# A four-layer graph network: scatter rounds of 4 columns instead of 8, and a pair table zeroed in rows of 2560 bytes on 125 partitions

## The chip, the core and the metric

The kernel runs on one core of one Trainium2 chip. The core has five engines with instruction streams of their own: TensorE (PE, matmuls; PEld is its weight load), VectorE (DVE), ScalarE (ACT), GpSimd (POOL) and SyncE (SP, which here only issues transfers). Sixteen DMA engines move data between the DRAM and the on-chip memory of 128 partitions. The metric is the time of one execution in microseconds (us); less is better.

## What is computed

Four graph layers follow each other on 3125 nodes with 256 features and 50000 edges; `dst` is sorted, `edge_weight` belongs to the edges. Cut to what matters:

```python
edge_index = jnp.stack([src, dst])
deg = jnp.maximum(segment_sum(ones, dst), 1.0)
h = relu(layernorm(x)); x = x + L0(h, src, dst, edge_weight, ...)   # sum of weighted neighbours, two dense layers with batch norm
h = relu(layernorm(x)); x = x + L1(h, edge_weight, ..., edge_index) # two weighted graph convolutions
h = relu(layernorm(x)); x = x + L2(h, deg ** -0.5, ...)             # one graph convolution, normalised by degree
h = relu(layernorm(x)); x = x + L3(h, edge_index, ...)              # two graph attention layers, 4 heads and 1 head
```

Every layer sums over the edges that end in a node. The kernel turns this into dense products: it builds once a table with one entry for each pair (destination, source), and multiplies with it in all layers.

## The kernel before

**The table.** `pairs` lies in DRAM: 25 blocks of 128 rows (125 nodes each, `Q = 125`), 3125 columns, two floats for each entry (sum of the weights, number of edges), 80.0 MB in all, 3.2 MB a block. It is made in three steps, each on engines of its own.

**Zeroing (SP).** 25 transfers `pairs<-R` (line 391), one for each block, at most four unfinished (`ZQ = 4`). Each copies a zeroed strip of R on 128 partitions to the table, in rows of 1000 bytes (`ZR = 25`, 250 floats, 3200 rows). Before transfer i, from the fifth on, SP waits until transfer i-4 has landed and then adds one to `zero_ok`: the count of blocks that may be written. After the 25 transfers come 26 small loads of weights (lines 394 to 406), and only then the loads of the table. SP works through its list in order.

**Matching (PE and DVE).** The edges are laid out in 400 columns of 125; 50 windows (`NSC`) of `SC = 8` columns. One scatter can't hold the same entry twice, and scatters in flight together must not meet at one entry. So for each window PE spreads the keys (line 673), DVE compares (`same`, line 1317, mask and count), PE sums the values of equal keys (`sums`, line 684), and DVE writes the merged values and keys (`merged`, lines 1333 to 1339). Of equal keys in a window one stays, the others go to a trash area behind the table.

**Scatter (POOL).** 400 indirect transfers (line 590), one for each column, add the 125 merged values to the table in DRAM. A round is one window of 8. The order in a round is columns 7, 1 to 6, 0: only column 0 can share a destination with column 7 of the round before, and so waits until that round has landed. At the start of a round POOL waits for `merged`, for `zero_ok` (by a register from `bneed`, for the first 16 rounds; from round 16 on, line 574, for all 25 blocks), for the round before the last, and by a register from `rwait` for the last round where destinations are long. `rounds_done` counts landed rounds.

**Layer 0 (PE).** 40 units (`PUNITS`): 8 groups of row blocks (`SIZES = 4,4,4,4,4,2,2,1`) by 5 parts. SP loads a unit of the table into one of two buffers (`pair_load`, line 421); the first unit of a group waits for `rounds_done` (line 415), each from the third on for PE's use of the unit before the last. PE multiplies it (line 711, into `l0_pe`) and transposes it (line 731); ACT stores the two transposed planes to DRAM as `wt_d` and `ct_d` (lines 1081 and 1084); DVE adds up (line 1426). Units come strictly in order. Behind the last unit the dense layers begin (line 632), and the rest of the kernel, which the change doesn't touch, follows.

Of the kernel before, what the change touches and what calls it, by code (L numbers as in the profile page):

```python
# [5 lines left out]
ALU = mybir.AluOpType  # L6
# [3 lines left out]
I32 = mybir.dt.int32  # L10
# [21 lines left out]
ZR = 25  # L32
KB = SC // 4
# [60 lines left out]
def gnn_stack(nc, x, src, dst, edge_weight, eps0, W01, b01, g01, be01, W02, b02, g02, be02,  # L94
              W11, b11, W12, b12, Wl1, bl1, root_idx, W2, b2, W31, as31, ad31, b31, gnw, gnb, gnms,
              W32, as32, ad32, b32, out):
    with ExitStack() as ctx:
# [111 lines left out]
        touch = B[:, S0 + 4 * ECC:S0 + 4 * ECC + 4 * NSC].rearrange("p (k t) -> p k t", k=4)  # L209
        landed = B[:, S0 + 4 * ECC + 4 * NSC:S0 + 4 * ECC + 5 * NSC]  # L210
        rwait = sb("rwait", [128, NSC], I32)
# [16 lines left out]
        bneedf = sb("bneedf", [128, NSC])  # L228
        bminf = sb("bminf", [128, NSC])
        tnum = sb("tnum", [128, NSC])  # L230
        rsel = PT[:, 0:len(PG) * NSC].rearrange("p (g t) -> p g t", g=len(PG))
        rneedf = sb("rneedf", [128, len(PG)])
        rneed = sb("rneed", [128, len(PG)], I32)
        later = sb("later", [128, 2, 2, SC])
        nlat = sb("nlat", [128, 2, SC])
        keyf = sb("keyf", [128, 2, SC])
        e1f, e2f = [Fb[0:Q, k * CW:k * CW + EC] for k in (4, 5)]
        bneed = sb("bneed", [128, NSC], I32)
# [119 lines left out]
        ORDER = [SC - 1] + list(range(1, SC - 1)) + [0]  # L358
# [13 lines left out]
        def _(sp):  # L372
# [9 lines left out]
            flat = pairs[0:TRASH, :].rearrange("(i p r c) t -> i p r (c t)", p=128, r=ZR, c=N // ZR)  # L382
            zero = R[:, 0:2 * N // ZR].unsqueeze(1).to_broadcast([128, ZR, 2 * N // ZR])
            sp.dma_start(pairs[TRASH:TRASH + 2 * SC * 128, :].rearrange("(p c) t -> p (c t)", p=128),
                         R[:, 0:4 * SC]).then_inc(S("zero_tail"), 16)
            for i in range(NB + ZQ):
                if i >= ZQ:
                    sp.wait_ge(S(f"zeroed{i % ZQ}"), 16 * (i // ZQ))
                    sp.sem_inc(S("zero_ok"), 1)
                if i < NB:  # L390
                    sp.dma_start(flat[i], zero).then_inc(S(f"zeroed{i % ZQ}"), 16)
            w_in = S("w_in")
# [14 lines left out]

            def pair_load(i):  # L410
                g, part = PUNITS[i]
                j0, nb = PG[g]
                if part == 0:
                    windows = sp.value_load(rneed[0:1, g:g + 1], min_val=1, max_val=NSC)
                    sp.wait_ge(S("rounds_done"), windows)
                    sp.sem_inc(S("pairs_begun"), 1)
                if i >= 2:
                    sp.wait_ge(S("l0_pe"), 4 * (i - 1))
                    sp.wait_ge(S("tr_pe"), PB * (i - 1))
                    sp.wait_ge(S("deg_done"), i - 1)  # L420
                sp.dma_start(PR[i % 2][:, 0:nb, :, :],
                             pair_rows[j0:j0 + nb, :, part * PW:(part + 1) * PW, :].rearrange("m p c t -> p m c t"))\
                    .then_inc(S(f"prow{i % 2}"), 16)

            sp.wait_ge(S("merged"), NSC)
            sp.wait_ge(S("rneed_made"), 1)
            for i in range(len(PUNITS)):
                pair_load(i)
# [115 lines left out]
        def _(pool):  # L544
# [13 lines left out]
            g.iota(tnum[0:1, :], pattern=[[1, NSC]], base=1, channel_multiplier=0,  # L558
                   allow_small_or_imprecise_dtypes=True).then_inc(S("pool_consts"), 1)
            g.iota(landed[0:1, :], pattern=[[16 * SC, NSC // 2], [0, 2]], base=0, channel_multiplier=0,  # L560
# [6 lines left out]
            for t in range(NSC):  # L567
                pool.wait_ge(S("merged"), t + 1)
                if t < NSC // 3:
                    blocks = pool.value_load(bneed[0:1, t:t + 1], min_val=1, max_val=NB)  # L570
                    pool.wait_ge(S("zero_ok"), blocks)
                    pool.sem_inc(S("rounds_begun"), 1)
                elif t == NSC // 3:
                    pool.wait_ge(S("zero_ok"), NB)
                if t >= 2:
                    pool.wait_ge(S(f"scattered{t % 2}"), 16 * SC * (t // 2))
                if t == 3:
                    pool.wait_ge(S("rwait_made"), 1)
                if 1 <= t < 3:
                    pool.wait_ge(S(f"scattered{(t - 1) % 2}"), 16 * SC * ((t + 1) // 2))  # L580
                elif t:
                    before = pool.value_load(rwait[0:1, t - 1:t], min_val=16 * SC, max_val=16 * SC * (NSC // 2))
                    pool.wait_ge(S(f"scattered{(t - 1) % 2}"), before)
                    pool.sem_inc(S("rounds_begun"), 1)
                for i in ORDER:
                    if i == ORDER[-1] and t:
                        pool.wait_ge(S(f"scattered{(t - 1) % 2}"), 16 * SC * ((t + 1) // 2))
                        pool.sem_inc(S("rounds_done"), 1)
                    c = t * SC + i
                    pool.indirect_dma_start(pairs, bass.IndirectOffsetOnAxis(ap=key_u[:, c:c + 1], axis=0),  # L590
                                            val[:, c, :], None, compute_op=ALU.add).then_inc(S(f"scattered{t % 2}"), 16)
            pool.wait_ge(S(f"scattered{(NSC - 1) % 2}"), 16 * SC * (NSC // 2))
            pool.sem_inc(S("rounds_done"), 1)
# [15 lines left out]
        def _(pe):  # L609
# [631 lines left out]
        def _(dve):  # L1241
# [4 lines left out]
            v_.memset(R[:, 0:2 * N // ZR], 0.0).then_inc(S("zero_made"), 1)  # L1246
# [31 lines left out]
            need = ps[0:1, 7, 0:ECC].rearrange("o (t i) -> o t i", t=NSC)  # L1278
            link(v_.tensor_reduce(out=bneedf[0:1, :], in_=need, axis=AX_X, op=ALU.max))
            ts(bneed[0:1, :], bneedf[0:1, :], 1.0, None, ALU.add).then_inc(S("need_made"), 1)  # L1280
# [646 lines left out]
```

## Time and profile before

| | |
|---|---|
| median of 3 runs | 4002.75 us (4000.36 to 4007.54) |
| the profiled execution: time, and span on the page | 4003.21 us, 4001.5 us |
| PE, DVE, POOL busy | 87%, 63%, 16% of the span |
| start of layer 0's first unit on PE | 446.7 us |
| first product behind layer 0 | 998.0 us |

The times in the rows count from the start of the span. The profiled execution took 1.7 us more than its span; these lie outside it. A queue name such as SPq stands for the instruction that issues a transfer on SP. "Idle before <- X" names what ended an engine's idle time; "issue" says that nothing the profile shows ended it.

### The profile page before, as it was taken

Reading aid. Unit: us, or ns where it says so; the run is one execution under the profiler, and the core shown is the slowest. Engines: PE = TensorE matmul, PEld = TensorE weight load, DVE = VectorE, ACT = ScalarE, POOL = GpSimd, SP = SyncE. Lnnn points to the kernel's source line nnn. Section 1 sums busy time; section 2 is a strip of 40 time slices with the busy share of each in tenths; the row PEclk is TensorE's granted clock in tenths of the full one; section 3 lists DMA queues with packets and bytes.
Section 4 is the critical chain, followed back from the end, with each engine's and each line's share of the span. In section 5 each row is a group of like instructions: output and inputs, shape, how many; then the busy total and the mean of one; then the engine's idle time right before and its main releaser. Section 6 shows DMA issues by size and latency. Waiting matters only on the chain. (4 is left out here: it accounts for less than half of the span.)

```text
span 4001.5 us, 34829 instructions
## 1 busy us (share of the span) xinstructions
PE 3501.2 (87%) x13268; PEld 2022.5 (51%) x13268; DVE 2502.1 (63%) x3523; ACT 835.9 (21%) x1097; POOL 650.6 (16%) x463
## 2 busy tenths in 40 slices
PE   6888599587899999989952999999999999975998
PEld 6887477475455455445441444444444444453444
DVE  9999133133501012143458988998998899856997
ACT  0010133232400000122300222222222223232222
POOL 2772688882000000000000000000000000011000
PEclk6555799798899999989965999999999999986999
DMA  9999899798143434412135222222222222275222
GB/s 195 205 204 217 221 301 299 188 271 198 64 142 124 135 125 133 130 42 68 54 113 185 67 62 89 71 81 73 79 89 65 90 80 82 69 251 177 67 66 67
DMA packets 311735, 524.03 MB, mean 131 GB/s; under 512 B 91521, under 2 KB 232727, under 8 KB 310039
## 3 DMA queue, kind: packets, MB, share of 16 engines
q1 hardware_dynamic: 197489, 441.37, 38.7%
q10 hardware_dynamic: 52480, 60.01, 5.2%
q0 software_dynamic: 61600, 20.44, 4.6%
q8 instruction: 105, 1.72, 0.2%
q14 instruction: 61, 0.50, 0.0%
HBM read 361.99 MB, written 159.75 MB: 130 GB/s over the span
## 5 line engine op out<-in xcount | busy, mean ns | idle before, releaser
L983 PE MATMUL ps<-R,B 125*128 125x500 f32 x2800 | 1093.6, 542 | 18.4 <-DVE R L1804 11.0
L983 PEld LDWEIGHTS ps<-R,B 125*128 125x128 f32 x2800 | 503.3, 190 | 588.7 <-issue 543.7
L590 POOL DMA_INDIRECT pairs<-w x400 | 620.5, 1551 | 304.5 <-issue 212.1
L828 PE MATMUL ps<-R,H 125*128 125x500 f32 (+1 forms) x1400 | 554.6, 553 | 35.0 <-DVE R L1577 21.7
L1181 ACT ACTIVATE R<-R,asc 125x1625 f32<-125x1625 f32 (+1 forms) x200 | 320.1, 1601 | 1075.3 <-DVE R L1791 1075.3
L598 POOL DMA_DIRECT2D B<-ct_d x50 | 27.1, 546 | 2701.5 <-PE ps L983 2566.6
L1804 DVE SCALAR_TENSOR_TENSOR R<-R 125x1625 f32<-125x1625 f32 (+1 forms) x250 | 445.1, 1780 | 0.0
L1791 DVE SCALAR_TENSOR_TENSOR R<-H,asc 125x1625 f32<-125x1625 f32 (+1 forms) x200 | 369.0, 1846 | 110.6 <-PE ps L990 85.5
L828 PEld LDWEIGHTS ps<-R,H 125*128 125x128 f32 x1400 | 259.0, 195 | 316.5 <-issue 313.8
L711 PE MATMUL ps<-R,H 125*128 125x375 f32 (+1 forms) x1000 | 307.1, 455 | 96.1 <-DMA R<-pairs 96.0
L1666 DVE SCALAR_TENSOR_TENSOR Fb<-R,asc,Fb 125x1625 f32<-125x1625 uint16 (+1 forms) x192 | 353.9, 1843 | 5.5 <-DVE Fb L1666 0.5
L983 PE MATMUL ps<-R,H 125*128 125x500 f32 (+1 forms) x700 | 274.6, 549 | 21.4 <-DVE R L1804 19.6
L711 PEld LDWEIGHTS ps<-R,H 125*128 125x128 f32 x1000 | 190.1, 198 | 172.6 <-issue 58.6
L1426 DVE TENSOR_TENSOR Fb<-Fb,ps 128x250 f32<-128x250 f32 (+1 forms) x140 | 67.4, 481 | 335.4 <-PE ps L711 272.5
L684 PE MATMUL ps<-Fb,R 125*125 125x4 bf16 x1800 | 234.7, 248 | 46.4 <-DVE R L1317 38.6
L828 PE MATMUL ps<-R,B 125*128 125x500 f32 (+1 forms) x700 | 266.8, 538 | 1.6 <-ACT R L1138 0.9
L684 PEld LDWEIGHTS ps<-Fb,R 125*125 125x125 bf16 x1800 | 224.3, 219 | 63.0 <-DVE R L1317 54.1
L731 PE MATMUL ps<-ident,R 125*125 125x125 f32 x1250 | 173.6, 288 | 44.9 <-ACT PT L1097 28.8
L983 PEld LDWEIGHTS ps<-R,H 125*128 125x128 f32 x700 | 126.3, 193 | 163.5 <-issue 131.2
L1317 DVE SCALAR_TENSOR_TENSOR R<-ps,Fb,R 125x500 bf16<-125x500 f32 (+3 forms) x400 | 205.7, 537 | 2.3 <-PE ps L673 2.3
L828 PEld LDWEIGHTS ps<-R,B 125*128 125x128 f32 x700 | 126.9, 190 | 140.6 <-issue 139.4
L731 PEld LDWEIGHTS ps<-ident,R 125*125 125x125 f32 x1250 | 164.3, 199 | 64.6 <-ACT PT L1097 32.9
(285 smaller groups left out, 2971.6 us busy)
## 6 DMA issues: line engine op xcount, KB each, us to landing
pairs<-R SPq DMA_DIRECT2D x25, 3125.0 KB, 42.3
R<-ct_d SPq DMA_DIRECT2D x175, 406.2 KB, 3.2
R<-ct_d SPq DMA_DIRECT2D x175, 375.0 KB, 3.1
R<-pairs SPq DMA_DIRECT2D x25, 2500.0 KB, 11.2
R<-wt_d SPq DMA_DIRECT2D x50, 812.5 KB, 4.4
R<-wt_d SPq DMA_DIRECT2D x50, 750.0 KB, 4.2
wt_d<-R ACTq DMA_DIRECT2D x13, 1250.0 KB, 9.9
wt_d<-B ACTq DMA_DIRECT2D x12, 1250.0 KB, 9.5
```

Source lines behind the costliest of these rows:

```text
L590: pool.indirect_dma_start(pairs, bass.IndirectOffsetOnAxis(ap=key_u[:, c:c + 1], axis=0), val[:, c, :], None, compute_op=ALU.add).then_inc ...
L684: last = mm(ps[0:Q, 4 + t % 2, c * 4:(c + 1) * 4], TW[c0][:, c * Q:(c + 1) * Q], vals[:, t * SC + c0, :], start=c0 == 0 and c == 0, stop=c ...
L711: last = mm(ps[:, n % 4, 0:w], H[0:Q, j0 + m, k * 128:(k + 1) * 128], PR[i % 2][0:Q, m, o:o + w, 0], start=m == 0, stop=m == nb - 1 and no ...
L731: last = tr(ps[0:Q, 4 + 2 * (n % 2) + t, m * Q:(m + 1) * Q], PR[i % 2][0:Q, m, b * Q:(b + 1) * Q, t], ident[0:Q, 0:Q])
L828: last = mm(ps[:, bank, at:at + w], rows[0:Q, j, f * 128:(f + 1) * 128], TL[q % TS][0:Q, o:o + w], start=j == 0 and at == 0, stop=j == NB ...
L983: last = mm(ps[:, bank, at:at + w], rows[0:Q, j, f * 128:(f + 1) * 128], TT[q % TR][0:Q, o:o + w], start=j == 0 and at == 0, stop=j == NB ...
L1181: a(t, t, ACT.Exp, bias=s2).then_inc(S("l3_exp"), 1)
L1317: last = stt(TW[c][:, b * CW + lo:(b + 1) * CW], ps[0:Q, (t % 2) * 2 + b, lo:CW], k, mask, ALU.is_equal, ALU.mult, accum_out=later[0:Q, t ...
L1426: tt(z, z, ps[:, n % 4, 0:w], ALU.add).then_inc(S("l0_ev"), 1)
L1666: stt(dst, t, score, dst, ALU.min, ALU.max).then_inc(S(name), 1)
L1791: stt(TT[q % TR][0:Q, 0:w], u[0:Q, 0:w], s8, u[0:Q, w:2 * w], ALU.add, ALU.max).then_inc(S("l3_a"), 1)
L1804: stt(t, t, 1.0, lc, ALU.min, ALU.mult).then_inc(S("l3_t"), 1)
```

## The change

- A round of the scatter is now 4 columns (`MG = 4`, 100 rounds). The matching still runs in 50 windows of 8 columns, but compares only inside each half: `same` makes one comparison for a column where it made one or two, and `sums` makes 20 matmuls for a window instead of 36. `nlat` and its addition are gone.
- POOL has eight semaphores (`first_two` and `last_two`, four of each, `LAND = 4`) instead of two. A round goes 3, 1, 2, 0. It waits at its start for the first two scatters of round k-2 (and, by two registers from the new `rwait`, for rounds k-1 and k-2 where destinations are long; rounds 1 to 5 always wait for all of the round before), before its third scatter for the last two of round k-2, and before its fourth for the first two of round k-1.
- `zero_ok` is asked for by register up to round 63 (`ZREG = 64`); round 64 waits for all 25 blocks. Round 64 is the place of the old round 32.
- The strip of zeros and the table are cut otherwise: `p=Q` (125 partitions), `ZR = 10` rows of `ZC = 320` entries, 2560 bytes. A block is still 3.2 MB.
- SP issues the loads of units 0 and 1 ahead of the 26 weight loads, the others behind them.

```diff
-ZR = 25
-KB = SC // 4
+ZR = 10
+ZC = 128 * N // Q // ZR
+MG = 4
+NMG = EC // MG
...
+        LAND = 4
+        ZREG = 64
+        ORDER = [MG - 1, 1, 2, 0]
...
-            flat = pairs[0:TRASH, :].rearrange("(i p r c) t -> i p r (c t)", p=128, r=ZR, c=N // ZR)
-            zero = R[:, 0:2 * N // ZR].unsqueeze(1).to_broadcast([128, ZR, 2 * N // ZR])
+            flat = pairs[0:TRASH, :].rearrange("(i p r c) t -> i p r (c t)", p=Q, r=ZR, c=ZC)
+            zero = R[0:Q, 0:2 * ZC].unsqueeze(1).to_broadcast([Q, ZR, 2 * ZC])
...
+            sp.wait_ge(S("merged"), NSC)
+            sp.wait_ge(S("rneed_made"), 1)
+            pair_load(0)
+            pair_load(1)
             w_in = S("w_in")
...
-            for i in range(len(PUNITS)):
+            for i in range(2, len(PUNITS)):
                 pair_load(i)
...
-            for t in range(NSC):
-                pool.wait_ge(S("merged"), t + 1)
-                if t < NSC // 3:
-                    blocks = pool.value_load(bneed[0:1, t:t + 1], min_val=1, max_val=NB)
+            for k in range(NMG):
+                if k % 2 == 0:
+                    pool.wait_ge(S("merged"), k // 2 + 1)
+                if k < ZREG:
+                    blocks = pool.value_load(bneed[0:1, k:k + 1], min_val=1, max_val=NB)
                     pool.wait_ge(S("zero_ok"), blocks)
                     pool.sem_inc(S("rounds_begun"), 1)
-                elif t == NSC // 3:
+                elif k == ZREG:
                     pool.wait_ge(S("zero_ok"), NB)
...
+                for n, i in enumerate(ORDER):
+                    if n == 2 and k >= 2:
+                        last_two(k - 2)
                         pool.sem_inc(S("rounds_done"), 1)
+                    if n == 3 and k:
+                        first_two(k - 1)
+                    c = k * MG + i
...
-                    for c in range(c0, SC):
+                    for c in range(c0, c0 // MG * MG + MG):
...
-                for b in range(c // 4, KB):
-                    lo = (c % 4) * Q if b == c // 4 else 0
-                    mask = TRI[:, 0:CW - lo] if b == c // 4 else ones[0:Q, 0:1].to_broadcast([Q, CW])
-                    last = stt(TW[c][:, b * CW + lo:(b + 1) * CW], ps[0:Q, (t % 2) * 2 + b, lo:CW], k, mask,
-                               ALU.is_equal, ALU.mult, accum_out=later[0:Q, t % 2, b, c:c + 1])
+                lo, b = c % MG * Q, c // MG
+                stt(TW[c][:, b * CW + lo:(b + 1) * CW], ps[0:Q, (t % 2) * 2 + b, lo:CW], k, TRI[:, 0:CW - lo],
+                    ALU.is_equal, ALU.mult, accum_out=later[0:Q, t % 2, c:c + 1]).then_inc(S("same_made"), 1)
```

On SP, the end of the zeroing. Before, the last zeroing transfers are followed by the weight loads (`wA`, `wB` and `w` are weights; the `zeroed` semaphores say that a block has landed):

```order
L391 DMA pairs<-R 3200x1x250 [waits zeroed2]
L391 DMA pairs<-R 3200x1x250 [waits zeroed3]
L391 DMA pairs<-R 3200x1x250 [waits zeroed0]
L394 DMA wA<-in_L_gnn_W 128x2x256 [waits zeroed1,zeroed2,zeroed3,zeroed0]
L394 DMA wA<-in_L_gnn_W 128x2x256 x2
L394 DMA wA<-in_L_gnn_W 128x4x256
L394 DMA wB<-in_L_gnn_Wl 128x4x256
L394 DMA wB<-in_L_gnn_W 128x2x256
```

and now:

```order
L393 DMA pairs<-R 1250x1x640 [waits zeroed2]
L393 DMA pairs<-R 1250x1x640 [waits zeroed3]
L393 DMA pairs<-R 1250x1x640 [waits zeroed0]
L400 TENSOR_LOAD rneed [waits zeroed1,zeroed2,zeroed3,zeroed0,rneed_made,merged]
L400 ISA x2
L407 DMA R<-pairs 128x4x1250 [waits rounds_done]
L407 DMA R<-pairs 128x4x1250
L417 DMA wA<-in_L_gnn_W 128x2x256 x3
L417 DMA wA<-in_L_gnn_W 128x4x256
```

The table side of a zeroing transfer goes from 3200 rows of 250 floats to 1250 rows of 640, and the first two unit loads stand ahead of the weight loads; both still stand behind the last zeroed block.

On POOL, a round in the middle of the zeroing. Before (`bneed` and `rwait` are the registers' sources):

```order
L570 TENSOR_LOAD bneed [waits merged]
L570 ISA x2
L582 TENSOR_LOAD rwait [waits zero_ok,scattered1]
L582 ISA x2
L590 DMA pairs<-w 10002048x2 [waits scattered0]
L590 DMA pairs<-w 10002048x2 x6
L590 DMA pairs<-w 10002048x2 [waits scattered0]
```

and now, for half as many scatters (`rwait` lies in B):

```order
L582 TENSOR_LOAD bneed [waits merged]
L582 ISA x2
L595 TENSOR_LOAD B [waits zero_ok,first_two2]
L595 ISA x2
L600 TENSOR_LOAD B [waits first_two3,last_two3]
L600 ISA x2
L610 DMA pairs<-w 10002048x2 [waits last_two2]
L610 DMA pairs<-w 10002048x2
L610 DMA pairs<-w 10002048x2 [waits last_two2]
L610 DMA pairs<-w 10002048x2 [waits first_two3]
```

Three register loads now stand between four scatters and the next four, where two stood between eight and eight, and the last scatter of a round waits for scatters of the round before that were issued five and six places earlier, where it waited for one issued eight places earlier.

## Rows read from the trace of the kernel before

**Rows 1.** SP's timeline: start us, us, queue, line, operation, count.

```profile
2.01 0.31 SPq L378 DMA_DIRECT2D X<-in_x  x1
2.36 24.80 SPq L379 DMA_DIRECT2D idx_i<-in_L_gnn_root_idx  x1
...
28.14 367.10 SPq L391 DMA_DIRECT2D pairs<-R  x25
415.86 1.93 SPq L394 DMA_DIRECT2D wA<-in_L_gnn_W  x4
...
437.31 543.89 SPq L421 DMA_DIRECT2D R<-pairs  x40
```

**Rows 2.** Timeline of PE, DVE and POOL: the ends of matching and of layer 0.

```profile
393.39 0.17 DVE L1339 TENSOR_TENSOR w<-keyf,trash 125x8 uint32<-125x8 f32 x1
...
446.72 0.50 PEld L711 LDWEIGHTS ps<-R,H 125*128 125x128 f32 x2 [54.02 <-issue]
...
786.92 7.77 PE L711 MATMUL ps<-R,H 125*128 125x375 f32 x16 [39.96 <-DMA R<-pairs]
...
998.04 10.30 PE L632 MATMUL ps<-Fb,wA 128*128 128x500 f32 x22
```

**Rows 3.** Stretches of the zeroing: PE, PEld, DVE, ACT, POOL busy, PEclk, DMA share, GB/s.

```profile
200.00:290.00 90.00, 78.31 (x537) 74.03 (x537) 88.71 (x380) 12.62 (x26) 75.05 (x50) 0.50 1.17 204
340.00:410.00 70.00, 45.63 (x323) 43.45 (x323) 52.58 (x227) 0.00 (x0) 0.00 (x0) 0.50 1.07 223
```

**Rows 4.** The same columns, with only the load of X, then only the store x_d<-X.

```profile
8.00:12.00 4.00, 0.00 (x0) 0.00 (x0) 3.48 (x5) 0.00 (x0) 0.00 (x0) 1.00 0.34 121
...
2044.00:2048.00 4.00, 4.00 (x21) 4.00 (x21) 1.09 (x2) 0.00 (x0) 0.00 (x0) 0.50 0.31 128
```

**Rows 5.** DMA queues, 10 to 26 us (X alone), then 640 to 700 us (layer 0).

```profile
q1 hardware_dynamic: 1890, 1.94, 34.0%
...
q10 hardware_dynamic: 4814, 6.85, 40.0%
q0 software_dynamic: 4641, 0.04, 14.0%
```

**Rows 6.** POOL's timeline: start us, us, idle before it.

```profile
67.95 1.79 POOL L590 DMA_INDIRECT pairs<-w  x1 [64.05 <-SPq L389]
...
81.17 1.55 POOL L590 DMA_INDIRECT pairs<-w  x1 [0.31 <-issue]
90.60 1.55 POOL L590 DMA_INDIRECT pairs<-w  x1 [7.88 <-DMA pairs<-w]
92.45 1.55 POOL L590 DMA_INDIRECT pairs<-w  x1 [0.30 <-issue]
...
114.34 1.55 POOL L590 DMA_INDIRECT pairs<-w  x1 [9.21 <-DMA pairs<-w]
...
302.35 1.55 POOL L590 DMA_INDIRECT pairs<-w  x1 [7.43 <-issue]
...
417.19 1.55 POOL L590 DMA_INDIRECT pairs<-w  x1 [87.28 <-issue]
```

**Rows 7.** All scatters: ns min/median/max, first and last start; landing at 110:200, at 700:760.

```profile
L590 POOL DMA_INDIRECT pairs<-w x400: 1541/1552/1792, 68.0 to 927.4; - x134
...
DMA to landing us min/median/max: 5.7/10.0/11.2
...
DMA to landing us min/median/max: 2.9/6.6/8.8
```

**Rows 8.** SP's timeline, loads of units 2, 19, 20 and 21, 22 and 23; SP's waits.

```profile
464.57 0.36 SPq L421 DMA_DIRECT2D R<-pairs  x1
...
718.46 0.36 SPq L421 DMA_DIRECT2D R<-pairs  x1
777.93 0.91 SPq L421 DMA_DIRECT2D R<-pairs  x2
803.52 0.36 SPq L421 DMA_DIRECT2D R<-pairs  x1
817.58 0.36 SPq L421 DMA_DIRECT2D R<-pairs  x1
...
SPq L416 <- POOLq L588: 102.5, 4, 58.4
```

**Rows 9.** DVE's timeline: one of the comparisons against the other half.

```profile
374.30 0.74 DVE L1317 SCALAR_TENSOR_TENSOR R<-ps,Fb,ones 125x500 bf16<-125x500 f32 x1
```

More of the change, by code:

```diff
@@ L391, in _, with pair_load @@
                     sp.dma_start(flat[i], zero).then_inc(S(f"zeroed{i % ZQ}"), 16)
+            def pair_load(i):
+                g, part = PUNITS[i]
+                j0, nb = PG[g]
+                if part == 0:
+                    windows = sp.value_load(rneed[0:1, g:g + 1], min_val=1, max_val=NMG)
+                    sp.wait_ge(S("rounds_done"), windows)
+                    sp.sem_inc(S("pairs_begun"), 1)
+                if i >= 2:
+                    sp.wait_ge(S("l0_pe"), 4 * (i - 1))
+                    sp.wait_ge(S("tr_pe"), PB * (i - 1))
+                    sp.wait_ge(S("deg_done"), i - 1)
+                sp.dma_start(PR[i % 2][:, 0:nb, :, :],
+                             pair_rows[j0:j0 + nb, :, part * PW:(part + 1) * PW, :].rearrange("m p c t -> p m c t"))\
+                    .then_inc(S(f"prow{i % 2}"), 16)
+            sp.wait_ge(S("merged"), NSC)
+            sp.wait_ge(S("rneed_made"), 1)
+            pair_load(0)
+            pair_load(1)
             w_in = S("w_in")
@@ L585, in _ @@
-                for i in ORDER:
-                    if i == ORDER[-1] and t:
-                        pool.wait_ge(S(f"scattered{(t - 1) % 2}"), 16 * SC * ((t + 1) // 2))
+                if k >= 2:
+                    first_two(k - 2)
+                if k == LAND + 2:
+                    pool.wait_ge(S("rwait_made"), 2)
+                if 1 <= k < LAND + 2:
+                    first_two(k - 1)
+                    last_two(k - 1)
+                elif k:
+                    one = pool.value_load(rwait[0:1, 0, k - 1:k], min_val=32, max_val=32 * (NMG // LAND))
+                    pool.wait_ge(S(f"first_two{(k - 1) % LAND}"), one)
+                    pool.sem_inc(S("rounds_begun"), 1)
+                    pool.wait_ge(S(f"last_two{(k - 1) % LAND}"), one)
+                    pool.sem_inc(S("rounds_begun"), 1)
+                    two = pool.value_load(rwait[0:1, 1, k - 2:k - 1], min_val=32, max_val=32 * (NMG // LAND))
+                    pool.wait_ge(S(f"last_two{(k - 2) % LAND}"), two)
+                    pool.sem_inc(S("rounds_begun"), 1)
@@ L592, in _ @@
-            pool.wait_ge(S(f"scattered{(NSC - 1) % 2}"), 16 * SC * (NSC // 2))
-            pool.sem_inc(S("rounds_done"), 1)
+                                            val[:, c, :], None, compute_op=ALU.add)\
+                        .then_inc(S(f"{'first' if n < 2 else 'last'}_two{k % LAND}"), 16)
+            for k in range(NMG - 2, NMG):
+                first_two(k)
+                last_two(k)
+                pool.sem_inc(S("rounds_done"), 1)
             def hc_load(r):
```

96 lines of the change are left out of this document (32 added, 64 removed).

## Prediction

> **What bounds the kernel now.** I read four things, in this order.
>
> First SP's own timeline [rows 1]. SP issues the 25 zeroing transfers from 28.1 us, leaves them at 415.9, spends 21.4 us on the weight loads, and issues the first load of the table at 437.3. Matching is over at 393.4 [rows 2], so it isn't what layer 0 waits for: PE has stood idle for 54 us when its first unit arrives at 446.7 [rows 2]. The start of layer 0 hangs on the end of the zeroing, because SP works in order.
>
> Second the gaps ahead of layer 0's units. Units 0 to 19 follow each other every 14.9 us (loads of units 2 to 19: 464.57 to 718.46, 17 steps); then PE waits 40.0 us for unit 20, since its load was held until the scatter had passed the group's blocks [rows 2, 8]. Behind that the units run through to the first dense product at 998.0 [rows 2].
>
> Third POOL's metronome [rows 6]: one scatter every 1.855 us (1.55 busy, 0.30 idle), also across the borders of rounds. It stops for 64 us at the start, for 7.9 and then 9.2 us behind the first two rounds, for 87.3 us at the round that wants all 25 blocks, and for 7.4 us and less in a few places. The last scatter starts at 927.4 [rows 7].
>
> Fourth, how many DMA engines a transfer keeps busy. That decides this case. In the zeroing the 16 engines are all busy (share 1.17 with scatters beside it, 1.07 without; packets overlap, so it can pass 1) and write 204 and 223 GB/s [rows 3]. But the load of X has 125 partitions, and while it runs alone the share is 0.34, at 121 GB/s; the store `x_d<-X`, also 125 partitions, shows 0.31 and 128 GB/s [rows 4]. 5/16 is 0.31: a transfer on 125 partitions runs on five engines, at 25.6 GB/s each.
>
> **Part 1, the zeroing.** The strip of zeros now has 125 partitions. What was spread over 16 engines will be on five, if X's transfers are the model: they have 125 on both sides, the new one 125 on the side of R and 1250 on the side of the table, and no row shows that pair. The Trainium skill ("DMA: Bandwidth & Descriptors", the section on why a DMA increments its semaphore by 16) says that the hardware generator "picks the largest k ≤ 16 that divides both of those dim sizes", which for 125 and 1250 is five, and for 128 and 3200 sixteen; by that rule, the trace agrees for all the shapes that it has alone (0.31, 0.34).
>
> The price of a block of 3.2 MB. Lower bound: 128 GB/s, rows of 25600 bytes [rows 4], 25.0 us. X's rows of 1024 bytes cost 1890 packets on five engines in 16 us, 42.3 ns each [rows 5], against 40.0 at 25.6 GB/s: 2.3 ns for a packet. A row of 2560 bytes is then 102 ns, and 250 of them on each engine 25.6 us. The upper bound is from the stores of layer 0, which share the engines with loads: 6.85 MB in 60 us at 40% of 16 engines [rows 5], 17.8 GB/s for a busy engine, 36 us a block. I take 25.6, since the two lone streams on five engines are nearest. Scatters take part: 14% of the engines' time [rows 5]; the old zeroing fell from 223 to 204 GB/s beside them, 9% [rows 3]. They will be beside some 80% of the new zeroing: +7%, bounds 0 and 14%. So 27.5 us a block, 688 us for 25, from the same start at 28.1: **the zeroing ends at 716** (653 to over 800) instead of 415.
>
> A second rule speaks for the change. The same page ("How a descriptor splits into AXI transactions") cuts transfers at 256-byte borders, so that rows of 1000 bytes leave ragged ends and rows of 2560 don't. The zeroing did run at only 12.8 GB/s for an engine [rows 3] where X's load had 24. By this rule alone the zeroing would be shorter; that is worked out as a rival below, from rows.
>
> **Part 2, SP's order.** Unit 0's load now follows the last zeroed block directly: 21.4 us less [rows 1]. The weight loads stand ahead of unit 2 instead. Unit 2 was issued 27.3 us behind unit 0 [rows 1, 8], the weight loads take 21.4, so nothing is late; their transfers may delay unit 2 by a microsecond or two, and I put them at nothing. Unit 0 is issued at about 717.5.
>
> **Part 3, matching.** Four comparisons of at most 0.74 us [rows 9] leave each of 50 windows: some 140 us, and 16 of 36 matmuls beside them. Matching ends near 255 instead of 393. Worth nothing: layer 0 waits for SP until 717, and POOL, at 14.8 us for 8 scatters, was never held by matching.
>
> **Part 4, the scatter.** The first: SP has to get its first four transfers out before it reports block 0. From 28.1 to the first scatter at 68.0 [rows 1, 6] that is 40 us, with 15.5 a block (388 us for 25 [rows 1]); with 25.6 to 27.5 a block it is some three blocks' worth at most, about 75, so POOL starts near 105. Rounds 1 to 5 each wait for the whole round before, 7.9 to 9.2 us each [rows 6]: five times, 43 us, where it was two. Then the metronome, if nothing else holds it: 16 scatters for a block, 29.7 us, slightly slower than the zeroing's 27.5, so `zero_ok` doesn't hold it again up to round 64, which is reached at 105 + 43 + 256 x 1.855 + 10 (stops as the 7.4 one [rows 6]) = 633. There it waits for all blocks, until 716: about 83 us, as before. Then 144 scatters, 267 us and some 10 of stops: the end at 993 instead of 927.
>
> The new waits inside a round are for scatters issued at least six places earlier, 11.1 us. Landing takes 10.0 at the median beside the old zeroing, 11.2 at most, 6.6 in a calmer stretch [rows 7]. So they cost from nothing to a few us a round, and only in the zeroing, where round 64 has 83 us to spare. More instructions for each scatter (three register loads for four) may bring more stops as that of 7.4 us: 10 us or so, in the same reserve.
>
> **Part 5, layer 0 behind it.** From unit 0's load to the first dense product: 998.0 - 437.3 = 560.7 us. Of that the 40.0 in front of unit 20 go [rows 2]: its load would be ready at 717.5 + 296 = 1013, and POOL has passed round 80 near 850. What is late next is PE itself, 14.1 us a unit at its best [rows 8]. The second half runs without scatters, which end at 993; units slower than 14.1 gain a little: 10 us, from 0 to 20. So 511 us.
>
> **Sum.** 717.5 + 511 = 1228.5 instead of 998.0: 230 us more. Nothing behind it changes. 4003.2 + 230 = **4233 us**; the profiled execution is 0.5 us from the median, which I neglect.
>
> **Rival A: the zeroing gets faster.** Either the generator cuts the new pair of shapes over 10 or 16 engines, or what held the old zeroing was its 1000-byte rows and the number of engines is not what counts. At about 300 GB/s (layer 0's stretches reach more) it ends near 295; unit 0 follows at 296. Then POOL is the bound: start near 60, 43 us of rounds 1 to 5, 742 of scatters, 20 of stops, done with landing at 873 instead of 936. Layer 0 would stop in front of unit 20 until 723, and end near 935: 63 less, **3940 us**. For it: 12.8 GB/s an engine is poor. Against it: 0.31 and 0.34, twice. 11%.
>
> **Rival B: five engines, but slower ones.** Rows of 2560 bytes to DRAM at 17.8 GB/s an engine: 36 us a block, 899 in all, unit 0 at 929, **4444 us**. For it: the old zeroing had even less for an engine. Against it: with 16 engines it wrote 223 GB/s, and five would write 128 at most, so what held the 16 together (223 GB/s at a share of 1.07) need not hold five. 10% for a time above my range.
>
> **Rival C: the scatter becomes the bound.** If every round had to wait for a full landing (destinations that touch, or landings of over 20 us behind five loaded engines), a round would take 7.4 + 8.5 = 16 us, 100 rounds 1600 from 105 on, and layer 0 would end near 1765: **4770 us**. It decides from where POOL is later than 993 + 170 at its end, that is 4.7 us more for each of the last 36 rounds. Those run after the zeroing, at landings of 7 us against 11.1 allowed, and 50000 sorted edges over 3125 nodes give 16 a node, far from a whole column of 125. 4%.
>
> **How the numbers follow.** Forecast (five engines, the zeroing's end between 653 and 800) 73%, A 11%, B 10%, C 4%, no difference that can be told 2%. Its own range: the end of zeroing at 653 to 800, 511 - 10 to 511 + 10 behind it, gives 4160 to 4327, and I round it outward to 4155 and 4330. That holds 73%, and what C and B leave inside it brings it near 80. A lies so far off that reaching it would cover 200 us of nothing for 11%, and I leave it out. A measurement of this kernel can tell 0.2%, 8 us. Faster by more 11%, same 2%, slower by more 87%.
>
> **What would show it.** In the profile of the changed kernel: the DMA share between 130 and 250 us near 0.4 to 0.5 (five sixteenths and the scatters) at about 115 to 125 GB/s, where it was 1.17 and 204; SP's zeroing record from 28 to about 716; the first unit load at about 717, the weight loads behind it; POOL's first scatter near 105, five stops of 8 to 9 us, one long stop ending with the zeroing; matching ended near 255 and PE idle from then on for over 450 us; no long wait in front of unit 20; the first dense product near 1228. A share above 1 in the zeroing would make me wrong at the root (A); a share of 0.31 with under 100 GB/s would be B; POOL's last scatter behind 1160 would be C.

## The result, and where the time went

The changed kernel takes **4230.0 us** (median of 8 runs, 4223.0 to 4238.2) against 4003.7 (8 runs, 3996.6 to 4007.5): a ratio of 1.0567, 95% interval 1.0554 to 1.058. The profiled execution took 4226.15 us, with a span of 4224.4. That is 5.7% slower, 226 us; 4233 was forecast.

The zeroing first. SP's timeline of the changed kernel (start us, us, queue, line, operation, count), which answers to [rows 1, 8]:

```profile
28.57 639.83 SPq L393 DMA_DIRECT2D pairs<-R  x25
704.08 0.96 SPq L407 DMA_DIRECT2D R<-pairs  x2
705.08 8.40 SPq L417 DMA_DIRECT2D wA<-in_L_gnn_W  x4
...
735.83 0.67 SPq L429 DMA_DIRECT2D colw<-in_L_gnn_gn_ms  x1
736.63 0.50 SPq L407 DMA_DIRECT2D R<-pairs  x1
```

The 25 zeroing transfers are issued from 28.6 us on, and SP gets past the last one at 704, where it was 416. Unit 0's load follows at once; the weight loads fill 705.1 to 736.6, 31.5 us where they took 21.4. Four stretches of the changed kernel (PE, PEld, DVE, ACT, POOL busy, PEclk, DMA share, GB/s), against [rows 3], and the queues from 150 to 250 us (packets, MB, share of 16 engines):

```profile
40.00:60.00 20.00, 16.20 (x106) 15.39 (x107) 19.66 (x92) 0.00 (x0) 0.00 (x0) 1.00 0.33 130
150.00:250.00 100.00, 94.83 (x629) 92.29 (x628) 97.94 (x472) 12.62 (x26) 78.87 (x51) 1.00 0.50 119
250.00:400.00 150.00, 7.20 (x49) 6.77 (x49) 8.79 (x44) 0.00 (x0) 125.29 (x82) 1.00 0.50 117
600.00:700.00 100.00, 0.00 (x0) 0.00 (x0) 0.00 (x0) 0.00 (x0) 0.90 (x1) 1.00 0.32 127
```

```profile
q1 hardware_dynamic: 4594, 11.71, 31.3%
q0 software_dynamic: 7116, 0.05, 17.7%
```

Alone, the zeroing keeps a third of the 16 engines busy and writes 127 to 130 GB/s; beside the scatters it writes 117 to 119. Its queue's share is 31.3%, which is 5/16. Before, it was 204 to 223 GB/s at a share over 1 [rows 3]. PE and DVE don't move these figures: matching fills the second stretch and ends 9 us into the third, at the same rate. POOL's scatters do, by some 8% (127 to 130 against 117 to 119).

POOL's timeline (start, us, idle before), against [rows 6], then its scatters over the whole span and their landing from 110 to 600 us, against [rows 7]:

```profile
99.21 1.79 POOL L610 DMA_INDIRECT pairs<-w  x1 [95.33 <-SPq L391]
...
112.12 1.54 POOL L610 DMA_INDIRECT pairs<-w  x1 [5.56 <-DMA pairs<-w]
...
705.18 1.55 POOL L610 DMA_INDIRECT pairs<-w  x1 [104.29 <-issue]
```

```profile
L610 POOL DMA_INDIRECT pairs<-w x400: 1541/1552/1792, 99.2 to 970.5; - x134
...
DMA to landing us min/median/max: 4.6/5.7/7.1
```

And the end of matching on DVE, PE's long stop before layer 0 and the longest wait for a load within it, and the first dense product, against [rows 2]:

```profile
259.18 0.17 DVE L1351 TENSOR_TENSOR w<-keyf,trash 125x8 uint32<-125x8 f32 x1
...
713.01 5.09 PE L734 MATMUL ps<-R,H 125*128 125x375 f32 x8 [454.36 <-DMA R<-pairs]
...
748.44 7.15 PE L734 MATMUL ps<-R,H 125*128 125x375 f32 x16 [3.19 <-DMA R<-pairs]
...
1219.93 12.42 PE L655 MATMUL ps<-Fb,wA 128*128 128x500 f32 x29
```

Matching ends 134 us earlier, and PE then stands idle for 454 us, where it was 54. So layer 0 starts 266 us later (713.0 against 446.7). Some 44 us of that come back within it, most of them the stop of 40.0 us in front of unit 20 that is no longer there: the first dense product comes 221.9 us later than before, and from it to the end of the span it is 3004.5 us against 3003.5. The whole loss lies ahead of the dense product, in the one wait for `R<-pairs`.

### The profile page after: what moved, and what is told of

Read it like the earlier page. It is cut to its first block and busy times, and to the rows that moved or that the text cites. A ratio compares the mean times of both kernels' runs of the same rounds, so it can differ in the third digit from the quotient of the medians.

```text
span 4224.4 us, 33666 instructions
## 1 busy us (share of the span) xinstructions
PE 3389.4 (80%) x12468; PEld 1922.4 (46%) x12468; DVE 2367.2 (56%) x3072; ACT 835.5 (20%) x1097; POOL 650.5 (15%) x463
## 5 line engine op out<-in xcount | busy, mean ns | idle before, releaser
L1119 ACT ACTIVATE R<-ps 125x500 f32<-125x500 f32 (+2 forms) x100 | 50.6, 506 | 718.3 <-PE ps L754 660.7
L1335 DVE SCALAR_TENSOR_TENSOR R<-ps,Fb,R 125x500 bf16<-125x500 f32 (+3 forms) x400 | 191.0, 537 | 2.3 <-PE ps L696 2.3
```

The costliest lines, as they stand in the source:

```text
L1119: a(WST[s][0:Q, b, 0:nb * Q], ps[0:Q, 4 + 2 * (n % 2), 0:nb * Q], ACT.Copy)
L1335: stt(TW[c][:, b * CW + lo:(b + 1) * CW], ps[0:Q, (t % 2) * 2 + b, lo:CW], k, TRI[:, 0:CW - lo], ALU.is_equal, ALU.mult, accum_out=later[0 ...
```

## Experiments

Nine of the twelve kernels below differ from the changed one only in the strip of zeros: the number ZP of its partitions (and of rows of the table's view) and the number ZR of repetitions, one of them also in which partitions it takes. A block is always 3.2 MB in ZP x ZR rows of ZC pairs, ZC = 128 * N // ZP // ZR. In the changed kernel ZP is Q = 125 and ZR is 10; the first diff shows where ZP stands, and those behind it give the two values alone.

They ran on two chips: the kernel before took 3977.2 and 3968.1 us on one and 4026.9 on the other, so ratios, each against the kernel before on the same chip, are compared to about a per cent across chips, and stretches of the traces more finely. Which chip gave the changed kernel's own 4230 us isn't known. Stretches are all in the columns above.

Three figures say where the chips differ. The old strip wrote 227 GB/s from 40 to 60 us in the kernel before's own trace, and 239 in the first experiment below, without a scatter in either. The new strip lets unit 0's load out at 704.1 us in the changed kernel and at 704.3 in one with five engines on the second chip. And from the first dense product to the end of the span every one of the 14 traces takes 3003 to 3013 us. So a part of what sets the chips apart is the speed of the old strip, which is in the kernel before and hence in every ratio.

### Which part costs the time

**The changed kernel with the old zeroing.**

```diff
-ZR = 10
-ZC = 128 * N // Q // ZR
+ZP = 128
+ZR = 25
+ZC = 128 * N // ZP // ZR
...
-            flat = pairs[0:TRASH, :].rearrange("(i p r c) t -> i p r (c t)", p=Q, r=ZR, c=ZC)
-            zero = R[0:Q, 0:2 * ZC].unsqueeze(1).to_broadcast([Q, ZR, 2 * ZC])
+            flat = pairs[0:TRASH, :].rearrange("(i p r c) t -> i p r (c t)", p=ZP, r=ZR, c=ZC)
+            zero = R[0:ZP, 0:2 * ZC].unsqueeze(1).to_broadcast([ZP, ZR, 2 * ZC])
```

> The changed kernel with the old cut of the zeroing (128 partitions, 25 rows of 1000 bytes); the rounds of 4, the matching and SP's new order stay. My theory (five engines make the zeroing long, and all of the loss is there): the zeroing ends near 416 again, the scatter starts at 68, stops five times for some 8 us, never waits for the blocks at round 64, and the scatter's end near 880 is the bound; unit 20 of layer 0 is released near 736, the first dense product comes near 947 instead of 1220: 3950 us. Rival theory (the rounds of 4 with more waits and register loads, or the weight loads behind the first units, cost a good part of it): 4050 us or more.

Measured: 3926.5 us, 0.9866 (0.985 to 0.9883). The first stretch, behind it the same one in the kernel before, and SP's zeroing:

```profile
40.00:60.00 20.00, 16.20 (x105) 15.40 (x105) 19.66 (x92) 0.00 (x0) 0.00 (x0) 1.00 1.12 239
```

```profile
40.00:60.00 20.00, 15.75 (x105) 14.29 (x105) 19.59 (x91) 0.00 (x0) 0.00 (x0) 0.50 1.12 227
```

```profile
27.51 347.26 SPq L394 DMA_DIRECT2D pairs<-R  x25
...
397.82 0.94 SPq L408 DMA_DIRECT2D R<-pairs  x2
```

With the rest of the change in place, undoing the strip brings back 239 GB/s, unit 0's load at 398 instead of 704, and 297 us of the span (3927.2); by the 18 us that SP is past the old strip earlier here than in the kernel before (397.8 against 415.9), a small part of the 297 may be the chip's. The ratio is the one forecast (3950 against 4003.7 is 0.9866), so the rival, that the rounds of 4 cost a good part, is out. The rest of the change (rounds of 4, the shorter matching, SP's order) is a gain of 1.3% by itself.

**The old kernel with the new zeroing.**

```diff
-ZR = 25
+ZR = 10
+ZC = 128 * N // Q // ZR
...
-            flat = pairs[0:TRASH, :].rearrange("(i p r c) t -> i p r (c t)", p=128, r=ZR, c=N // ZR)
-            zero = R[:, 0:2 * N // ZR].unsqueeze(1).to_broadcast([128, ZR, 2 * N // ZR])
+            flat = pairs[0:TRASH, :].rearrange("(i p r c) t -> i p r (c t)", p=Q, r=ZR, c=ZC)
+            zero = R[0:Q, 0:2 * ZC].unsqueeze(1).to_broadcast([Q, ZR, 2 * ZC])
...
-            v_.memset(R[:, 0:2 * N // ZR], 0.0).then_inc(S("zero_made"), 1)
+            v_.memset(R[:, 0:2 * ZC], 0.0).then_inc(S("zero_made"), 1)
```

> The kernel before with the new cut of the zeroing alone (125 partitions, 10 rows of 2560 bytes). My theory: the zeroing ends near 700; the old round 16 waits for all blocks, so that 272 of the 400 scatters (505 us) come behind it, the last lands near 1217, and the first dense product comes 61 us later at 1278: 4283 us, worse than the changed kernel, since there only 144 scatters are left at that point. Rival theory (layer 0 alone, as in the changed kernel, sets the end: zeroing, weight loads, 512 us): 4245 us. If the zeroing isn't the cause: near 4003 us.

Measured: 4264.8 us, 1.0718 (1.07 to 1.0736). SP's timeline, and POOL's stop for all blocks:

```profile
27.38 619.76 SPq L392 DMA_DIRECT2D pairs<-R  x25
...
702.71 283.97 SPq L422 DMA_DIRECT2D R<-pairs  x20
```

```profile
683.20 1.55 POOL L591 DMA_INDIRECT pairs<-w  x1 [331.84 <-issue]
```

The strip alone costs 7.2%. The zeroing is over 20 us earlier than in the changed kernel, because POOL stands still for 332 us of it and takes no part of the engines; but the scatters then end at 1198 us, and layer 0 stops for them three times (9.6, 43.2 and 3.9 us). The time lies between the two forecasts, 4283 us and 4245. In the changed kernel the strip costs 7.0 points (1.0567 against 0.9866); as closely as two chips can be compared, the two parts of the change hardly touch each other.

### What of the strip costs it: engines or rows

Two readings were still open: five engines, or the row length. The engine count follows the greatest number up to 16 that divides both the strip's partitions and the table's rows of the view: 5 for 125 and 1250, 16 for 128 and 3200. The DMA shares below fit it in every strip; but in each of them the partitions alone give the same number, so that the table's rows count too is not shown here.

**Five engines, rows of about the old length.** ZP = 125, ZR = 25: rows of 1024 bytes.

```diff
-ZR = 10
+ZR = 25
```

> The changed kernel, zeroing from the same 125 partitions in 25 rows of 1024 bytes: five engines, shorter rows that still begin at 256-byte borders. If five engines are held by their own pace (42.3 ns for 1024 bytes in the load of X): 26.4 us a block where 2560 bytes took 25.0, the zeroing ends near 735, 30 us later than in the changed kernel: 4258 us on the first chip's scale, 1.064. If short rows cost as they did on 16 engines (223 against 389 GB/s): 70 GB/s, ends beyond 1100, 1.16 or more.

**Five engines, 25 partitions.** ZP = 25, ZR = 50: rows of 2560 bytes as in the changed kernel.

```diff
-ZP = 125
-ZR = 10
+ZP = 25
+ZR = 50
```

> The changed kernel, zeroing in the same 1250 rows of 2560 bytes on five engines, but from 25 partitions with 50 rows each. Theory b (few source partitions slow it): below 100 GB/s, the zeroing ends beyond 850 and the time is 1.09 or more. If only the number of engines counts: 128 GB/s without scatters, 117 with them, the zeroing ends near 704, 1.0567 as in the changed kernel.

The stretch of 40 to 60 us, first of the 1024-byte rows:

```profile
40.00:60.00 20.00, 16.20 (x105) 15.40 (x105) 19.66 (x92) 0.00 (x0) 0.00 (x0) 1.00 0.34 122
```

then of the 25 partitions:

```profile
40.00:60.00 20.00, 16.20 (x106) 15.39 (x107) 19.66 (x92) 0.00 (x0) 0.00 (x0) 0.50 0.33 130
```

One run each: 4278.0 us (1.062; 1.064 was forecast) and 4239.8 us (1.053; 1.0567 was forecast, and 10 us lie between the two kernels). On five engines the short rows cost 6% of the rate (122 against 130 GB/s; unit 0's load 44 us later than in the changed kernel), and a fifth of the partitions costs nothing: 704.3 against 704.1 for unit 0's load. The five engines are the price. Neither the number of partitions nor the row length comes near it.

**Sixteen engines, rows of 5000 bytes.** ZP = 128, ZR = 5.

```diff
-ZP = 125
-ZR = 10
+ZP = 128
+ZR = 5
```

> The changed kernel, zeroing from 128 partitions in 5 rows of 5000 bytes: 16 engines. Theory a (short rows with ragged ends held the old zeroing of 16 engines at 223 GB/s): 300 GB/s or more, the zeroing ends before 300, and 3935 us, since the scatter is then the bound. Theory b (16 engines writing to DRAM are held at some 220 GB/s whatever the row): ends near 400, and still some 3945 us, as layer 0's first 20 units have slack. The time tells little between a and b, the profile does.

Measured: 3904.5 us, 0.9809 (0.9792 to 0.9827). The stretch, SP's zeroing, and PE's stops in layer 0:

```profile
40.00:60.00 20.00, 15.78 (x104) 14.93 (x103) 19.66 (x93) 0.00 (x0) 8.01 (x6) 0.50 1.05 400
```

```profile
28.18 193.44 SPq L394 DMA_DIRECT2D pairs<-R  x25
```

```profile
455.10 7.21 PE L735 MATMUL ps<-R,H 125*128 125x375 f32 x16 [28.51 <-DMA R<-pairs]
573.99 7.47 PE L735 MATMUL ps<-R,H 125*128 125x375 f32 x16 [44.89 <-DMA R<-pairs]
693.19 7.26 PE L735 MATMUL ps<-R,H 125*128 125x375 f32 x15 [44.94 <-DMA R<-pairs]
```

The same 16 engines, as busy as with rows of 1000 bytes (1.05 against 1.12), move 400 GB/s instead of 239. So the row length counts too: 67% from 1000 to 5000 bytes on 16 engines, where from 1024 to 2560 on five it was 6%. These are not the same steps, but the figure for one engine says the same: 15 GB/s with rows of 1000 bytes on 16, 24 with rows of 1024 on five. A second difference stays untested: 1024 and 2560 are multiples of 256 bytes and 1000 is not. Neither is 5000, so ragged ends alone don't hold 16 engines down, but what they cost a short row no run here tells. Unit 0's load comes at 261 us, 137 earlier than with the old rows, but the time falls by 22 only: the scatter is the bound now, and layer 0 stops for it three times in front of a new group. That is rival A's mechanism, from rows on 16 engines.

### Ten engines, and a limit that the first reading doesn't have

**Fifty partitions.** ZP = 50, ZR = 25: ten engines, rows of 2560 bytes.

```diff
-ZP = 125
-ZR = 10
+ZP = 50
+ZR = 25
```

> The changed kernel, zeroing in the same 1250 rows of 2560 bytes for a block, but from 50 partitions with 25 rows each, in place of 125 with 10. Theory of the engine count (the largest number up to 16 that divides the sizes of both sides: 10 of 50 and 1250): DMA share in the zeroing 0.62 and up, at 230 to 256 GB/s, the zeroing ends between 350 and 390, the scatter is the bound, near 3930 us. Rival (the row length or the 1250 rows of the table side set the rate, 5 engines or one rate whatever the partitions): the zeroing ends near 704 as before, 4225 us.

Measured: 4136.1 us, 1.0399 (1.0381 to 1.0417): a miss of over 5 points. The stretches and the landing of all scatters:

```profile
40.00:60.00 20.00, 16.20 (x106) 15.40 (x107) 19.66 (x92) 0.00 (x0) 0.00 (x0) 1.00 0.61 168
150.00:250.00 100.00, 95.01 (x628) 92.49 (x628) 98.00 (x472) 12.62 (x26) 54.53 (x36) 1.00 0.59 135
```

```profile
DMA to landing us min/median/max: 2.9/8.1/16.9
```

The count is right (0.61, ten of 16), the rate isn't: 168 GB/s, where ten engines at five engines' rate would be 256. Each is busy and moves 17 GB/s, where each of five moved 26. POOL, too, is stopped for landings in most rounds (179.0 us in all, 42.0 in the changed kernel). Something other than the engine count holds them. Four more strips were built to find it.

**Eighty partitions, rows of 8000 bytes, 16 engines.**

```diff
-ZP = 125
-ZR = 10
+ZP = 80
+ZR = 5
```

> The changed kernel, zeroing from 80 partitions in 5 rows of 8000 bytes: 16 engines, longer rows than the 5000 bytes on 128 partitions, which ran at 389 GB/s and 0.981 of the time before. Theory a (row length and 16 engines are all that counts): 380 GB/s or more, the same time as there within 0.3%, since the scatter is the bound in both. Theory b (few source partitions slow a zeroing; 50 of them gave 168 GB/s on ten engines): well below 380 GB/s, 250 or so, the zeroing ends near 350, and the scatter behind it lands later; 0.982 to 0.99.

**A hundred partitions, rows of 3200 bytes, ten engines.**

```diff
-ZP = 125
+ZP = 100
```

> The changed kernel, zeroing from 100 partitions in 10 rows of 3200 bytes: ten engines as with 50 partitions, twice the source partitions. Theory b (the source partitions held the ten engines at 168 GB/s): 230 to 256 GB/s, the zeroing ends near 370 and the time is near 0.985 of before. Theory c (ten engines are slow as such in this pattern, or the table side is): 130 to 170 GB/s again, ends near 600, and 1.04.

The stretch of 40 to 60 us with 80 partitions, and the landing of its scatters from 49 to 180 us:

```profile
40.00:60.00 20.00, 16.00 (x103) 14.93 (x101) 19.62 (x90) 0.00 (x0) 6.45 (x4) 0.50 1.00 273
```

```profile
DMA to landing us min/median/max: 21.2/26.9/32.7
```

and the stretch with 100 partitions:

```profile
40.00:60.00 20.00, 16.17 (x105) 15.39 (x106) 19.66 (x92) 0.00 (x0) 0.00 (x0) 0.50 0.63 208
```

Rows of 8000 bytes on 16 engines move only 273 GB/s from 80 partitions, where rows of 5000 from 128 moved 400. The kernel takes 4103.6 us, 1.0189 (1.0153 to 1.0224), although unit 0's load comes at 400, when it does with the old rows: the scatters land after 27 us at the median and POOL waits 250.4 us for them. The rate is near what theory b had (250), the time is 3 points above its range. A hundred partitions give 208 GB/s and 4065.2 us in one run (1.010), which lies between the two forecasts (230 to 256 and 130 to 170 GB/s). What is left is the source: how many partitions it has, or which. The last pair tells these two apart.

**Sixty-four partitions, low and middle.** Both 16 engines and rows of 5000 bytes; the views of the table are the same, and only the strip's partitions differ.

```diff
-ZP = 125
+ZP = 64
...
-            zero = R[0:Q, 0:2 * ZC].unsqueeze(1).to_broadcast([Q, ZR, 2 * ZC])
+            zero = R[0:64, 0:2 * ZC].unsqueeze(1).to_broadcast([ZP, ZR, 2 * ZC])
```

and in the second of them

```diff
-            zero = R[0:64, 0:2 * ZC].unsqueeze(1).to_broadcast([ZP, ZR, 2 * ZC])
+            zero = R[32:96, 0:2 * ZC].unsqueeze(1).to_broadcast([ZP, ZR, 2 * ZC])
```

> The changed kernel, zeroing in rows of 5000 bytes from partitions 0 to 63, 10 rows each: 16 engines, the row that reached 400 GB/s from 128 partitions (in the stretch of 40 to 60 us, with no scatters). Theory of the on-chip side (each 4 partitions, and those 32 further on within a half of 64, share one way out; partitions 0 to 63 have eight of 16 ways, at 25.6 GB/s): 205 GB/s in that stretch. Rival (rows and engines count alone): 400 GB/s.

> The same transfers from partitions 32 to 95 instead of 0 to 63. Theory of the on-chip side: those partitions have all 16 ways, 4 partitions each, so 390 to 400 GB/s in the stretch of 40 to 60 us, and the time near 0.981 of before. If the number of partitions (64) or of rows (640) was what slowed the run from partitions 0 to 63: the same rate as there.

The stretch with partitions 0 to 63:

```profile
40.00:60.00 20.00, 15.79 (x104) 14.94 (x103) 19.66 (x93) 0.00 (x0) 6.45 (x4) 0.50 0.99 200
```

and with partitions 32 to 95:

```profile
40.00:60.00 20.00, 15.80 (x104) 14.96 (x103) 19.66 (x93) 0.00 (x0) 8.59 (x6) 1.00 1.05 398
```

200 against 398 GB/s, and 4082.3 us (1.029) against 3909.5 (0.985), one run each, from nothing but the partitions read. All 16 engines are busy in both: the busy time of an engine doesn't tell what it moves. The number of partitions is 64 in both, so it is which ones: 0 to 63 reach half of what 32 to 95 or all 128 reach. The Trainium skill ("SBUF — State Buffer", the section on the DMA port swizzle) has a reason for it: 16 ports chosen by bits 4:2 and 6 of the partition number, so that 0..63 cover eight, at 27.2 GB/s each. The trace agrees, with 25 GB/s a port (200 over eight).

By the table in the same section of the Trainium skill the fullest port serves 8 of the 50 partitions and 8 of the 80; at 25 to 27.2 GB/s a port that gives, as an estimate, 156 to 170 and 250 to 272 GB/s. Measured were 168 and 273. For 100 partitions it would give 312 at least, and ten engines at 26 no more than 260: the 208 measured are under both. That several engines meet on one port at a time, since each has a run of neighbouring partitions, would fit, but is argued only; that stays open. At five engines the ports didn't show: 25 partitions and 125 gave the same 130 GB/s.

### SP's order

**The changed kernel with the weight loads ahead of units 0 and 1.**

```diff
-            sp.wait_ge(S("merged"), NSC)
-            sp.wait_ge(S("rneed_made"), 1)
-            pair_load(0)
-            pair_load(1)
             w_in = S("w_in")
...
+            sp.wait_ge(S("merged"), NSC)
+            sp.wait_ge(S("rneed_made"), 1)
+            pair_load(0)
+            pair_load(1)
             for i in range(2, len(PUNITS)):
```

> The changed kernel with the weight loads back in front of the first two unit loads; the zeroing on five engines stays. By my working unit 0 is 21 us later (31 as the weight loads now take) and some 5 of it come back, since unit 2 isn't held behind them: 16 to 26 us slower than the changed kernel, 1.061 to 1.063 of before where that had 1.0567. If the order is worth nothing: 1.0567.

Measured: 4225.2 us, 1.0647 (1.0626 to 1.0668). Two comparisons with the changed kernel disagree. By ratio it is 0.8 points slower (1.0647 against 1.0567), a little more than the 1.061 to 1.063 forecast; in microseconds it is 5 faster (4225 against 4230), where 16 to 26 slower was forecast. The changed kernel itself wasn't run on this chip, and the kernel before is 0.9% faster here. The traces side with the microseconds: the zeroing is the same to a microsecond (SP is past it at 702.9 and 704.1), the dense product comes 5.5 us earlier, and behind it the span is 8.3 us longer (3012.8 against 3004.5), the most that this stretch takes in any trace; from what, wasn't found. SP's timeline with the old order, and the dense product:

```profile
702.86 1.95 SPq L413 DMA_DIRECT2D wA<-in_L_gnn_W  x4
723.64 0.92 SPq L407 DMA_DIRECT2D R<-pairs  x2
```

```profile
1214.40 4.81 PE L655 MATMUL ps<-Fb,wA 128*128 128x500 f32 x9
```

So unit 0's load is 19.6 us later than in the changed kernel, and the dense product still earlier. ACT's waits say where the lead goes (waiting engine and line, what for, us in total, times, longest us). The changed kernel:

```profile
ACT R L1119 <- DMA ct_d<-PT: 52.2, 8, 14.7
...
ACT B L1119 <- DMA ct_d<-B: 27.3, 7, 5.6
```

The same with the weight loads first:

```profile
ACT B L1119 <- DMA ct_d<-B: 21.5, 5, 4.9
...
ACT R L1119 <- DMA ct_d<-PT: 15.3, 4, 5.0
```

Units 0 and 1 now start while the weight loads are being issued and carried, unit 2's load is held behind them (3.2 us of PE's time at 748), and the first stores of layer 0, carried by the same DMA engines among all these, land late: ACT waits 14.7 us for one at 761, and PE another 4.8 behind ACT. The lead is 9.3 us at unit 4, 2.5 at unit 20, and gone at the end. In all ten kernels with units 0 and 1 first the longest of these waits is 10.7 to 14.8 us; in the four with the weights first it is 5.0 to 10.1. That the new order is the cause rests on this one edit and on that list; what it does to the time is nothing that these runs can tell from zero.

### What the old kernel needed

**One constant in the old kernel.** 128 partitions as before, rows of 5000 bytes.

```diff
-ZR = 25
+ZR = 5
```

> The kernel before with one number changed, its zeroing in 5 rows of 5000 bytes on 128 partitions in place of 25 of 1000. The zeroing ends near 261; the scatter starts at 42, stops twice for 8 us, never waits for the blocks, and its last starts near 815; layer 0 starts when matching ends, near 394, and PE is the bound from there: first dense product near 912. 0.984 of before, against 0.981 for the changed kernel with the same zeroing: the rounds of 4 and the shorter matching are then worth 12 us. If they are worth the 54 us by which the run with the old zeroing beat the kernel before: 0.987 or slower, no gain from the rows of their own.

Measured: 3893.9 us, 0.9815 (0.9799 to 0.9831), faster than forecast. SP's timeline, PE's first unit, and the dense product:

```profile
28.40 194.09 SPq L391 DMA_DIRECT2D pairs<-R  x25
...
395.37 0.92 SPq L421 DMA_DIRECT2D R<-pairs  x2
```

```profile
404.65 5.34 PE L711 MATMUL ps<-R,H 125*128 125x375 f32 x8 [10.99 <-DMA R<-pairs]
```

```profile
890.32 10.22 PE L632 MATMUL ps<-Fb,wA 128*128 128x500 f32 x22
```

SP is free at 269 and waits for matching, which ends at 394; from there PE runs through layer 0 with no further stop for a load, 495 us, since the scatter has 130 us more of a lead. With the changed kernel's shorter matching layer 0 starts at 261 instead of 395 and stops for the scatter instead, and ends within 9 us of this. So with a fast zeroing a single number gives what rounds of 4, four comparisons fewer and a new order give together (0.9815 and 0.9809), and they add nothing to it. In microseconds it is the fastest kernel of the study (3893.9 against 3904.5); by the ratios the two are equal.

## Why the prediction was right, and where not

- **Five engines at 25.6 GB/s.** Right: 0.33, 130 GB/s alone. The price for a block was put at 27.5 us beside scatters; from unit 0's load it is (704.1 - 28.6) / 25 = 27.0, the term mis-sized by 0.5 us a block. (The upper end of 800 had no row behind it: the bound of 36 us a block gives 928.) The zeroing ended at 704, not 716. Its premise, that the load of X is a model for this pair of shapes [rows 4], held, and the 25 partitions show that the five engines, not the 125 partitions, are the cause. The new strip in the old kernel and the old strip in the changed one show it from both sides.
- **POOL.** First scatter at 99.2 (said: near 105). Five stops behind rounds 1 to 5, as said, but 5.5 to 5.9 us each instead of 8.6. Round 64 was reached at 600.9 instead of 633: 6 us from the start, 15 from the stops, and the 10 us of other stops, taken from the 7.4 us one [rows 6], never came. The long stop grew to 104 us for it (said: 83), so none of this reached layer 0. From 705.2 the remaining 143 steps of 1.855 us end at 970.5 to the tenth; 10 us of stops were added there too, and 993 was said.
- **Landing beside the zeroing.** The step that failed in direction. The prediction took the 10.0 us of [rows 7] and weighed whether five loaded engines would make it longer. It became 5.7, and the new strip in the old kernel shortened its stops behind a round as well (5.0 us where it was 7.9). That the new zeroing leaves eleven engines free, where the old one held all 16, is a likely reason and not shown, and it can't be the whole one. Strips on ten engines leave six free, and POOL waited 179.0 us (50 partitions) and 136.6 us (100) for landings, but only 60.3 beside 16 engines at 400 GB/s. Rival C rested on the opposite and had no ground with this strip, but the 80 partitions show that its mechanism exists: landings of 27 us and 250 us of stops.
- **Metronome, matching.** 1.855 us with more register loads, as said, and matching ended at 259 (255), worth nothing at this zeroing.
- **Layer 0 and the weights.** 515.8 us from unit 0's load to the dense product (511 said). The near hit hides two mis-sized terms. The order was credited with 21.4 us and no delay; it brought none of it. And layer 0 without stops was put at 511, with 10 us saved of units slower than 14.1; where the weights are loaded first it takes 490.8 (changed kernel) and 495 (old one, rows of 5000 bytes). The first was 25 too good and the second some 20 too bad, which nearly cancel. The sentence that failed is that the weight loads' "transfers may delay unit 2 by a microsecond or two": it looked at unit 2 and not at the stores of units 0 and 1, which share the DMA engines with them; by how much is read from one edit.
- **Rival A** fell by the rows of the first stretch. Its second ground, that 1000-byte rows held the old zeroing, is true (239 against 400 GB/s): the row's length was worth 1.9% on 16 engines in the old kernel (0.6% in the changed one), and the change gave up eleven engines for longer rows. It had named what the better kernel needed. **Rival B** fell by 130 GB/s.

In the sum: 4233, less 13.4 for unit 0's load, and 4.8 more for layer 0 and 1.0 behind it, is 4225.4; the profiled execution took 4226.15.

## What to carry over

Before reshaping a DMA, find the greatest number up to 16 that divides the first dimension of both sides: in all the strips here it is the number of engines, and the DMA share in the trace, where the transfer runs alone, shows it (0.33, 0.61, 1.05). Then make rows long, and see that the partitions spread over SBUF's ports; a high share doesn't say that bytes flow, so read GB/s beside it. When a stage waits for one queue, an edit that moves work into the stage's start can pay its gain back through the stores and loads that it meets there; here all 20 us of the lead went that way.

## What was not expected of the hardware

- Row length at 16 engines: 239 GB/s for 1000 bytes (227 in the kernel before), 400 for 5000, at nearly the same share (1.12 and 1.05); at five engines 122 for 1024 and 130 for 2560.
- Source partitions at 16 busy engines: 200 GB/s from 0 to 63, 273 from 0 to 79, 398 from 32 to 95, 400 from 0 to 127.
- Ten engines are not twice five: 168 and 208 GB/s from 50 and 100 partitions, against 130.
- A scatter's landing follows congestion: 5.7 us beside five engines' zeroing, 10.0 beside the old one, 26.9 beside 80 partitions' at a DMA share of 1. Busy engines alone don't make it: at a share of 1.05 and 400 GB/s POOL waited 60.3 us in all for landings, at 0.99 and 200 GB/s 214.5.
- TensorE was granted 1.00 (2.4 GHz) in the stretch from 40 to 60 us in the changed kernel and 0.50 (1.2 GHz) with the same program but for the strip's 25 partitions. It isn't the chip alone: with partitions 0 to 63 it was 0.50 and with 32 to 95 it was 1.00, both on one chip. PE was busy 16.20 of 20 us and DVE 19.66 in the first two, and matching ended at 259 in both, so it cost nothing there. What sets it apart stays open.
